# Row half of a token list on GpSimd, seven shared chunks ahead of the experts, and the first rows split in attention

## The edit

1. `in_row` is made by GpSimd, which signals `rowed_ok`; TensorE waits for both halves. Groups have five entries, so there are 26 where there were 22. `row_f` is made last of its helpers and signals `rows_ok`.
2. `FIRST` is 7 and the loads, copies and low parts of the experts' weights have new places.
3. The first two chunks' rows are loaded, and the first one split, within attention; for this the buffers `yt`, `yh`, `yl` share an area with attention's `wh`, `xt`, `xn`, `xth`, `xtl`, and the first four stores of turned rows have semaphores of their own.
4. `silu` is cut in two, and `leave` stands between `silu` and the copy of the inner values (`inner_high`).
5. In the last stage the scales of a unit follow four gathers behind (`AHEAD` was 6), and a unit is finished four steps behind its sums instead of two.

```diff
+        rows = Area(ctx, nc, "rows", 3 * 8192)
+        turned = (rows.put("yt", [P, 2, 4, CC, P], F32, 0), rows.put("yh", [P, 2, CC, 512], F32R, 8192),
+                  rows.put("yl", [P, 2, CC, 512], F32R, 16384))
...
+                if h == 1 and i == NCH:              # attention, SyncE, product_step
+                    sp.wait_ge(s["psl_full"], HALVES * NPR * 2 + 4)
+                    for n in range(2):
+                        sp.wait_ge(s[f"ynt_first{n}"], 32)
+                    for n in range(2):
+                        load_turned(sp, sems, turned[0], ynt_d, n)
...
                 at(h, i - 2, moments3)               # attention, VectorE, product_step
+                if h == 1 and i == NCH + 3:
+                    split_low(nc, ve, sems, *turned, 0)
             flow(taps_step, product_step)
...
-                at(h, i - 5, turned)                 # attention, ScalarE, product_step
+                at(h, i - 5, turned_out)
+                if h == 1 and i == NCH + 3:
+                    split_high(nc, act, sems, turned[0], turned[1], 0)
...
-FIRST = 6
+FIRST = 7
...
-GROUP = 6
+GROUP = 5
-COPY_AT = {4 + 2 * e: e for e in range(13)} | {30: 13, 32: 14, 34: 15}
-LOW_AT = {5 + 2 * e: e for e in range(13)} | {32: 13, 33: 14, 35: 15}
+COPY_AT = {4 + 2 * e: e for e in range(13)} | {36: 13, 38: 14, 40: 15}
+LOW_AT = {5 + 2 * e: e for e in range(13)} | {37: 13, 39: 14, 41: 15}
+LOAD_AT = {2 * e: e for e in range(15)} | {38: 15}
...
+            for g in range(GROUPS):                  # second stage, GpSimd
+                if g == 0:
+                    po.wait_ge(s["rows_ok"], 1)
+                if g > 1:
+                    po.wait_ge(s["taken_ok"], g - 1)
+                for j in range(g * GROUP, min(g * GROUP + GROUP, LISTS)):
+                    t, k, w = j // TOPK, j % TOPK, j % (2 * GROUP)
+                    ins = nc.gpsimd.tensor_scalar(in_row[:, w], col[:, 0:P], row_f[:, k, t:t + 1], None, ALU.is_equal)
+                ins.then_inc(s["rowed_ok"], 1)
...
-            sh.split_high(act, 0)                    # second stage, ScalarE, ahead of its loop
...
                     sh.silu(act, n, m)               # second stage, ScalarE
                     if m == 1 and n > 0:
                         leave(n - 1)
+                    sh.inner_high(act, n, m)
...
-                    v.tensor_scalar(in_row[:, w], col[:, 0:P], row_f[:, k, t:t + 1], None, ALU.is_equal)
...
             choose()                                 # second stage, VectorE, ahead of its loop
-            sh.split_low(ve, 0)
             chosen()
...
                 pe.wait_ge(s["listed_ok"], g + 1)    # second stage, TensorE, take
+                pe.wait_ge(s["rowed_ok"], g + 1)
...
-    R, AHEAD = 8, 6
+    R, AHEAD = 8, 4
...
-    finish_at = {steps[k + 2]: sums_at[at] for k, at in enumerate(steps) if at in sums_at and k + 2 < len(steps)}
+    finish_at = {steps[k + 4]: sums_at[at] for k, at in enumerate(steps) if at in sums_at and k + 4 < len(steps)}
...
                     sh.silu(act, n, m)               # last stage, ScalarE
+                    sh.inner_high(act, n, m)
```

More of the change, by code:

```diff
@@ L77, in build_program @@
         raw = low.put("graw", [P, CC, 2 * FF], F32, 0), low.put("draw", [P, FT, C], F32, 4 * CC * 2 * FF)
-        attention(nc, x, xp, wd, gw, wsh, wdn, split, raw, xn_d, yn_d, ynt_d, x2_d, ident, ones, neg_half, eps, logits, top, pb)
         sems = {n: ctx.enter_context(nc.semaphore("sh_" + n)) for n in Shared.SEMS}
-        yt = sb("yt", [P, 2, 4, CC, P])
-        turned = yt, sb("yh", [P, 2, CC, 512], F32R), sb("yl", [P, 2, CC, 512], F32R)
+        rows = Area(ctx, nc, "rows", 3 * 8192)
+        turned = (rows.put("yt", [P, 2, 4, CC, P], F32, 0), rows.put("yh", [P, 2, CC, 512], F32R, 8192),
+                  rows.put("yl", [P, 2, CC, 512], F32R, 16384))
+        attention(nc, x, xp, wd, gw, wsh, wdn, split, raw, rows, sems, turned, xn_d, yn_d, ynt_d, x2_d, ident, ones, neg_half, eps, logits, top, pb)
         so = sb("so", [P, 4, C])
@@ L156, in skewed, with attention @@
         step(i, i % 2)
-def attention(nc, x, xp, wd, gw, wsh, wdn, split, raw, xn_d, yn_d, ynt_d, x2_d, ident, ones, neg_half, eps, logits, top, pb):
+def attention(nc, x, xp, wd, gw, wsh, wdn, split, raw, rows, sems, turned, xn_d, yn_d, ynt_d, x2_d, ident, ones, neg_half, eps, logits, top, pb):
     x_blk = xp.rearrange("(h u) (b j) c -> h (u b) j c", h=HALVES, j=J)
@@ L171, in attention @@
         wl = taps_low.put("wl", [P, CC, 2 * J, HEADS], F32R, 0)
-        wh = sb("wh", [P, CC, 2 * J, HEADS], F32R)
-        xt = sb("xt", [P, 2, 2, C])
-        xn = sb("xn", [P, 2, 2, C])
+        wh = rows.put("wh", [P, CC, 2 * J, HEADS], F32R, 0)
+        xt = rows.put("xt", [P, 2, 2, C], F32, 8192)
+        xn = rows.put("xn", [P, 2, 2, C], F32, 12288)
+        xth = rows.put("xth", [P, 2, 2, C], F32R, 16384)
+        xtl = rows.put("xtl", [P, 2, 2, C], F32R, 20480)
         st = sb("st", [P, 2, 2, 6])
@@ L178, in attention @@
         shift = sb("shift", [P, 2, 2])
-        xth = sb("xth", [P, 2, 2, C], F32R)
-        xtl = sb("xtl", [P, 2, 2, C], F32R)
         mx = sb("mx", [P, 2, 2, HEADS])
@@ L209, in attention @@
             z_ok xr_in0 xr_in1 x2_ok st3_ok mv3_ok yn_ok psy_full ynt_ok psg_full lg_ok
-            x2_out0 x2_out1 yn_out0 yn_out1 ynt_out0 ynt_out1 g_in g_hi""".split()
+            x2_out0 x2_out1 yn_out0 yn_out1 ynt_out0 ynt_out1 ynt_first0 ynt_first1 g_in g_hi""".split()
         s = {n: sem(n) for n in names}
@@ L281, in store_ynt @@
                 sp.wait_ge(s["ynt_ok"], n * 2 + 2)
-                sp.dma_start(ynt_d[bass.ds(n * 2, 2)].rearrange("n p c t -> p n c t"), ynt[:, n % 2]).then_inc(s[f"ynt_out{n % 2}"], 16)
+                sp.dma_start(ynt_d[bass.ds(n * 2, 2)].rearrange("n p c t -> p n c t"), ynt[:, n % 2]
+                             ).then_inc(s[f"ynt_{'first' if n < 4 else 'out'}{n % 2}"], 16)
             def taps_step(h, i):
@@ L301, in _ @@
                 for name in ("x2_out", "yn_out", "ynt_out"):
-                    sp.wait_ge(s[f"{name}{q}"], HALVES * NCH * 8)
+                    sp.wait_ge(s[f"{name}{q}"], HALVES * NCH * 8 - (32 if name == "ynt_out" else 0))
         @block.gpsimd
@@ L553, in normal2, with turned_out @@
                                          bias=shift2[:, q, 2 + t:3 + t]).then_inc(s["yn_ok"], 1)
-            def turned(n):
+            def turned_out(n):
                 q = n % 2
                 if n > 1:
-                    act.wait_ge(s[f"ynt_out{q}"], n // 2 * 16)
+                    act.wait_ge(s[f"ynt_first{q}"], min(n // 2, 2) * 16)
+                if n > 5:
+                    act.wait_ge(s[f"ynt_out{q}"], n // 2 * 16 - 32)
                 for t in range(2):
@@ L715, in split_high, with inner_high @@
     def split_high(self, act, n):
-        act.wait_ge(self.s[f"yt_in{n % 2}"], n // 2 * 16 + 16)
-        self.nc.scalar.activation(self.yh[:, n % 2].rearrange("p c (t n) -> p t c n", t=4), self.yt[:, n % 2], ACT.Copy
-                                  ).then_inc(self.s["yh_ok"], 1)
+        split_high(self.nc, act, self.s, self.yt, self.yh, n)
     def silu(self, act, n, m):
-        f, k, g = self.size(m), m % 2, (m + FT * n) % 4
+        f, k = self.size(m), m % 2
         act.wait_ge(self.s["gu_full"], n * FT + m + 1)
         self.nc.scalar.activation(self.sg[0:f, k], self.pb[2 * k][0:f, :], ACT.Silu).then_inc(self.s["sg_ok"], 1)
+    def inner_high(self, act, n, m):
+        f, k, g = self.size(m), m % 2, (m + FT * n) % 4
         act.wait_ge(self.s["hf_ok"], n * FT + m + 1)
@@ L735, in split_low @@
     def split_low(self, ve, n):
[L736 to L739, removed]
+        split_low(self.nc, ve, self.s, self.yt, self.yh, self.yl, n)
     def gated(self, ve, n, m):
@@ L796, in products, with split_high, split_low @@
                 self.down(pe, n, m)
+def split_high(nc, act, sems, yt, yh, n):
+    act.wait_ge(sems[f"yt_in{n % 2}"], n // 2 * 16 + 16)
+    nc.scalar.activation(yh[:, n % 2].rearrange("p c (t n) -> p t c n", t=4), yt[:, n % 2], ACT.Copy).then_inc(sems["yh_ok"], 1)
+def split_low(nc, ve, sems, yt, yh, yl, n):
+    ve.wait_ge(sems["yh_ok"], n + 1)
+    nc.vector.tensor_tensor(yl[:, n % 2].rearrange("p c (t n) -> p t c n", t=4), yt[:, n % 2],
+                            yh[:, n % 2].bitcast(F32).rearrange("p c (t n) -> p t c n", t=4),
+                            ALU.subtract).then_inc(sems["yl_ok"], 1)
 def load_turned(eng, sems, yt, ynt_d, n):
@@ L866, in route_and_share @@
         names = """so_ok e_in0 e_in1 e_hi e_lo iota_ok below_ok gap_ok exp_ok both_ok sums_ok cs_ok bcol_ok turn_ok
-            listed_ok taken_ok ids_ok""".split()
+            rows_ok listed_ok rowed_ok taken_ok ids_ok""".split()
         s = {n: ctx.enter_context(nc.semaphore("r_" + n)) for n in names}
@@ L877, in load_expert @@
                 sp.dma_start(eraw[:, e % 2:e % 2 + 1], we[e:e + 1].rearrange("e p w -> p e w")).then_inc(s[f"e_in{e % 2}"], 16)
```

(14 more changed lines are left out.)

## The program it belongs to

```python
x = x + layernorm(attn(layernorm(x), w_lin))       # x: (4, 2048, 256); 31-tap windows, 16 heads
x = x + layernorm(ffn(layernorm(x), ...))

# ffn, on the N = 8192 rows of its normalised input:
shared = silu(x @ shared_w_gate.T) * (x @ shared_w_up.T) @ shared_w_down.T      # inner width 704
shared = shared * sigmoid(x @ shared_gate_w.T)
probs = softmax(x @ gate_w.T)                       # 16 experts
rw, sel = top_k(probs, 2); rw = rw / rw.sum(-1)
g, h = split(einsum('nd,edf->nef', x, w_gate_up))   # inner width 128
expert_out = einsum('nef,efd,ne->nd', silu(g) * h, w_down, combine(sel, rw))
out = expert_out + shared
```

## Baseline

| what | value |
|---|---|
| median time | 1089.03 us |
| the profiled execution, its time and its span | 1088.95 us, 1086.9 us |
| busy: TensorE, VectorE, ScalarE, GpSimd | 959.6, 861.3, 557.3, 489.6 us |
| attention's last product / first gate-up product of the shared chunks | 385.24 / 394.52 us |
| first and last start of `in_row` | 440.6 / 571.6 us |
| TensorE busy 598 to 828 us (experts) | 211.44 of 230 us |
| TensorE busy 860 to 1065 us (last stage) | 200.80 of 205 us |
| 128 gathers of the last stage on GpSimd: busy, "issue" idle before them | 146.1, 35.8 us |
| VectorE's wait in front of the first `cx` (L1414), 859.77 us | 8.98 us |

### One profiled run, no edit

The page is one execution under the profiler, slowest core; times in us unless marked ns, Lnnn a source line. Parts: engine busy times, 40 slices in busy tenths (PEclk is TensorE's granted clock), DMA queues, the critical chain, the costliest instruction groups (busy, mean ns, idle before and its releaser), DMA issues. The chain is left out here.

```text
span 1086.9 us, 27047 instructions
## 1 busy us (share of the span) xinstructions
PE 959.6 (88%) x9256; PEld 843.6 (78%) x9257; DVE 861.3 (79%) x2402; ACT 557.3 (51%) x1314; POOL 489.6 (45%) x715
## 2 busy tenths in 40 slices
PE   5998898998899768887897999999998799999995
PEld 4767787886788657766676998999987688888884
DVE  5977998797999668888885688788884578878777
ACT  5994445899144532333235455555553345554553
POOL 4452556421355400000002665566644786777762
PEclk9998999999899769899989899999999899999998
DMA  5532678633468630221123655555575465555541
GB/s 170 170 96 70 185 228 253 197 123 84 116 191 241 204 117 15 79 72 49 49 68 107 153 172 170 165 168 171 171 156 174 150 180 175 175 169 189 157 145 49
DMA packets 154723, 156.86 MB, mean 144 GB/s; under 512 B 52480, under 2 KB 134528, under 8 KB 154624
## 3 DMA queue, kind: packets, MB, share of 16 engines
q1 hardware_dynamic: 136048, 112.40, 33.5%
q0 software_dynamic: 13056, 35.67, 12.3%
q10 hardware_dynamic: 5520, 7.47, 2.3%
HBM read 91.38 MB, written 64.11 MB: 143 GB/s over the span
## 5 line engine op out<-in xcount | busy, mean ns | idle before, releaser
L806 POOL DMA_INDIRECT xg<-yn_scratch,ids x144 | 136.9, 951 | 282.9 <-DVE ids L1046 188.0
L1334 POOL DMA_INDIRECT cy<-expert_rows,slots x128 | 146.1, 1141 | 54.1 <-issue 35.8
L765 PE MATMUL bank<-yh,gh 128*128 128x512 f32 x352 | 144.8, 411 | 19.4 <-DVE s_hf L745 9.1
L647 PE MATMUL bank<-xbd,am 128*32 128x68 f32 x4096 | 138.2, 304 | 11.0 <-DMA xbd<-xn_scratch 6.6
L765 PE MATMUL bank<-yl,gh 128*128 128x512 f32 x352 | 142.3, 404 | 0.0
L765 PE MATMUL bank<-yh,gl 128*128 128x512 f32 x352 | 141.9, 403 | 0.0
L647 PEld LDWEIGHTS bank<-xbd,am 128*32 128x32 f32 x4096 | 122.8, 129 | 18.5 <-issue 8.8
L765 PEld LDWEIGHTS bank<-yh,gh 128*128 128x128 f32 x352 | 68.8, 195 | 33.8 <-DVE s_hf L745 7.9
L1208 PE MATMUL bank<-eh,xh 128*128 x288 | 94.0, 327 | 0.6 <-DVE xl L1252 0.6
L1252 DVE TENSOR_TENSOR xl<-bank,xh 128x256 fp32r<-128x256 f32 x144 | 61.1, 424 | 34.1 <-ACT xh L1234 27.0
L1234 ACT ACTIVATE xh<-bank 128x256 fp32r<-128x256 f32 x144 | 55.2, 384 | 61.5 <-PE bank L1184 61.0
(11 more groups left out here) (191 smaller groups left out, 2865.7 us busy)
## 6 DMA issues: line engine op xcount, KB each, us to landing
expert_rows<-yo SPq DMA_DIRECT2D x144, 128.0 KB, 1.8
xbd<-xn_scratch SPq DMA_DIRECT2D x128, 72.0 KB, 2.3
xt<-xp SPq DMA_DIRECT2D x32, 256.0 KB, 2.7
xn_scratch<-xn SPq DMA_DIRECT2D x64, 128.0 KB, 2.7
xr<-x SPq DMA_DIRECT2D x32, 256.0 KB, 3.6
x_scratch<-x SPq DMA_DIRECT2D x32, 256.0 KB, 3.5
yn_scratch<-yn SPq DMA_DIRECT2D x32, 256.0 KB, 3.7
ynt_scratch<-ynt SPq DMA_DIRECT2D x32, 256.0 KB, 4.4
```

What stands on the lines that cost most here:

```text
L647: ins = nc.tensor.matmul(pso[q][t][J * b:J * b + J, g * MW:(g + 1) * MW], am[:, q, g, e, side], xbd[:, q, e + side, :, g], start=(g == 0 a ...
L765: ins = self.nc.tensor.matmul(self.pb[2 * k + half][:], w[:, c, col:col + P], y[:, n % 2, c, :], start=(j == 0), stop=(j == 5))
L806: return nc.gpsimd.indirect_dma_start(out=to, out_offset=None, in_=yn_d.rearrange("n p c -> (n p) c"), in_offset=bass.IndirectOffsetOnAxis ...
L1334: nc.gpsimd.indirect_dma_start(out=y[:, r, t, j], out_offset=None, in_=yg_d, in_offset=bass.IndirectOffsetOnAxis(ap=slots[:, 2 * unit + t, ...
```

## On the chip

Faster: a run takes 2.7% less time than it did.

The kernel after takes 1059.49 us, the median of four runs of 1058.64 to 1060.57 us, against 1089.04 us for the kernel before in the same comparison: a ratio of 0.9728, with a 95% interval of 0.9713 to 0.9744. The forecast was 1067 us, 1056 to 1079. The profiled execution took 1060.0 us, its span 1058.0 us.

| part of the span (us) | before | after | difference |
|---|---|---|---|
| start to first `gated` product of the early stage | 400.7 | 402.5 | +1.8 |
| from there to the experts' first transpose, with 6 chunks before, 7 after | 197.3 | 191.3 | -6.0 |
| from there to the first `silu` of the last stage | 233.7 | 233.6 | -0.1 |
| first to last `silu` of the last stage, with 10 chunks before, 9 after | 237.9 | 212.6 | -25.3 |
| from there to the end | 17.3 | 18.0 | +0.7 |

The account below looks back on a forecast made before the run. The prediction took TensorE to bound the last stage, at 23.46 us per chunk. Its sum was 1089 - 23.5 (moved chunk) + 0 (early stage with its late start) + 2 = 1067 us, range 1056 to 1079.

Parts of the forecast that it names:

- The moved chunk: Last stage: one chunk moved ahead of the experts takes away one TensorE period of 23.46 us there, minus 23.5 us.
- The early stage: Ahead of the experts: seven chunks fit in about the time of six, from 400.7 to 598 us, counted as 0.
- a late start of 3 us: Start of the early stage: the first gated product comes about 3 us later than 400.7 us.
- 36 us ahead of the list: Early stage, steps ahead of the list: shorter waits give them about 4 us.
- 122 us for the list: Early stage: 26 smaller groups at about 4.7 us each take 122 us, where 22 groups took 131 us.
- 33 us behind it: Early stage, behind the list: eight plain steps take 33 us.
- The early split: End of attention: the split waits for ScalarE until near 381 us, so VectorE's search ends near 395 instead of 385.7.
- The last stage, waits about even: Last stage: the 9 us wait for the scales goes, but gathers hold VectorE back by 10 to 12 us.
- 1 to 2 us in the tail: End of the last stage: VectorE's tail has two more units to finish, costing 1 to 2 us.
- The way to slower: Early stage: GpSimd's 128 row comparisons take over 1.1 us each, list 26 us longer and more, 1093 us; slower, chance 0.05.

## Looking back

### Why the prediction was right in its time, and where it failed

The main cause of the 29.5 us is idle time and slow-clock time of TensorE that three parts of the change took away: the row comparisons on GpSimd, `leave` ahead of the inner copy, and the later place of the last stage's scales and finishes. For the same 9256 products TensorE was idle 127.3 us before and 108.9 us after, and busy 959.6 us before and 949.1 us after, at a mean granted clock of 0.950 and 0.961. The seventh chunk ahead of the experts, which the prediction made its largest term, gave nothing: with six chunks, list groups of six entries and everything else of the change the kernel took 1057.07 us, 0.9728 of the kernel before, the same ratio as with seven.

**The moved chunk, minus 23.5 us (the step that failed).** The prediction took one period of TensorE, 23.46 us, from the last stage and let the early stage hold the chunk for nothing. Both halves look true as spans: the last stage fell by 25.3 us and the early stage, with one chunk more, by 6.0. But they do not say what the move brings. Against the run with six chunks the seventh costs 17.9 us early and saves 13.6 us late. The room in the early stage was made by other parts: with six chunks the stage is 23.9 us shorter than before. A seventh then adds 23.2 us of busy TensorE there and fills only 5.2 us of idle time. The saving late is less than a period, as GpSimd must serve the same 128 gathers beside fewer products: with ten chunks VectorE waited for no scale and TensorE never idled, with nine VectorE waited 10.7 us for them and TensorE idled 7.8 us. That the last stage fell by nearly the forecast 23.5 us is luck: of its 25.3 us the order of the scales brought 9.8 with ten chunks, for which the forecast had about nothing, and the other 15.5 came with the chunk and the rest of the change.

**The early stage, forecast as plus or minus 0 (right in its sum, wrong in its terms).** The terms were a late start of 3 us, 36 us ahead of the list, 122 us for the list and 33 us behind it, which from 400.7 us gives 594.7; the text carried 598 as before. Measured were 1.8, 39.9, 117.0 and 34.4 us, ending at 593.8. So the sum was within 1 us, and not adding it up was 3 of the 7.5 us between the forecast and the measured time. But the 4 us that shorter waits should save ahead of the list did not come: that piece took 39.9 us before and after. And the list came out 5 us shorter than forecast by a slip in counting: its steps took 4.65 us, much as the forecast had it (4.7), but between its first entry and its last there are 25 of them and not 26. With the row comparisons back on VectorE alone the list took 133.3 us and the kernel 1075.77 us, 0.9898 of before, or 0.017 x 1089 = 18.5 us of what the change brings (14.6 us in the early stage of the two traces). With the inner copy ahead of `leave` again the kernel took 1071.22 us, 0.9861, or 14.5 us (8.1 us in the traces). These parts overlap and are not to be added.

**The clock (not in the prediction).** It counted waits only at their length. In the kernel before, 3.65 us of waiting up to 471.35 us were followed by some 3.4 us in which products of 512 columns started 0.43 us apart instead of 0.23. Six chunks took 166.3 us of busy TensorE in the early stage at a granted clock of 0.94 and 158.0 us at 0.99 when the rest of the change was in place: 8.3 us that no list of waits shows.

**The early split, plus 3 us (right in the cause, somewhat high in the size).** The prediction read from the end of attention that ScalarE is free for the split only near 381 us and that VectorE's search would stand behind it, to end near 395. ScalarE made it at 381.25 us, VectorE waited 7.58 us, and the search ended at 394.9. The first gated product came 1.8 us later than before, of which 0.4 us lie in attention's end: counted from attention's last product it was 16.8 us against 15.4. With the split put back behind the search, and the rows still loaded early, that stretch took 13.0 us and the kernel 1054.77 us, the shortest of all that were timed.

**The last stage, waits about even, and 1 to 2 us in the tail (even in sum, wrong in what was waited for and in the price).** It said that the wait for scales goes and that gathers hold VectorE back by 10 to 12 us instead. The one long wait of 9.0 us went, but in its place stood nine waits of at most 3.6 us, 10.7 us in all, and eight of them ended 0.1 us after GpSimd had made the scale, which stands behind gathers in GpSimd's order; gathered rows as such were waited for 2.5 us. TensorE waited 9.7 us there after, 9.8 before. Before, one wait was 6.9 us long and the granted clock in the first 46 us of the stage was 0.93; after, none was over 3.0 us and the clock was 1.00. So here equal waits cost less when they were short. What that left out is the size of the scales' change: done alone, with ten chunks, it takes the last stage from 237.9 to 228.1 us and the kernel to 1078.76 us, 0.9914; undone with nine chunks it makes the stage 227.4 us instead of 212.6 and the kernel 1074.07 us, 0.9856. The tail grew by 0.7 us. The period itself fell from 23.46 to 23.30 us (1.4 us over nine chunks). The order of the scales did not do it (23.47 with that alone), nor the seventh chunk (23.25 with six); which of the rest did is open.

**The way to slower (did not come).** GpSimd's comparisons would have had to take over 1.1 us each. They took 0.62 us as a rule and 0.78 on average, 97.0 us in a stretch of 123.2, and GpSimd itself waited 26.7 us for TensorE to free the buffers. The forecast's 0.3 to 0.5 us, for which no row stood, was too low, as even beside an idle VectorE they took 0.60; they were off the path all the same. "Held up by VectorE" was right in kind: 31 of the 128 took 0.80 to 2.79 us, each of them started while VectorE subtracted one SBUF tensor from another.

### What to carry to other kernels

Where a change moves work from one stage into another that has gaps, ask first what the gaps are worth when they are closed without it: if the same engine bounds both stages, the move itself brings about nothing, and here it only shifted 17.9 us against 13.6. Count a wait of the engine that bounds a stage at more than its length when the granted clock falls behind it; here several short waits cost less than one long wait of about the same sum. When an instruction is moved forward on an engine that works in order, look at what stands behind it there: the split that was to take away a wait of 7.4 us held a search of 11 us back. And when one piece of a stage is compared before and after, cut both traces at the same event, and count the steps between the cuts.

### What the runs showed of the hardware

- A comparison `tensor_scalar` of 128x128 bf16 took 617 ns on GpSimd as a median, 595 at least and 2793 at most, and 246 ns on VectorE. While GpSimd made 128 of them, the medians of VectorE's own comparisons of 144 columns were 248 and 307 ns against 249 and 309 before; in four variants with the same work on GpSimd the first of the two was 264 to 281.
- How long GpSimd's comparison took went by what VectorE ran when it started. In the kernel after, the 31 that started during a VectorE subtraction of two tensors in SBUF (`s_hl`, `s_hh`, `yl`, `el`) took 799 to 2793 ns; the other 97 took 595 to 707, with a median of 618 beside VectorE's own comparisons. The four variants with the same work on GpSimd show the same, but for one comparison of 1102 ns. The longest ones span several subtractions in a row, as this one in the kernel after:

```profile
529.28 1.21 DVE L818 TENSOR_TENSOR yl<-yt,yh 128x1024 fp32r<-128x1024 f32 x1
...
529.65 2.79 POOL L934 TENSOR_SCALAR in_row<-col,row_f 128x128 bf16<-128x128 bf16 x1 [1.33 <-PE bank L1117]
...
530.41 0.68 DVE L763 TENSOR_TENSOR s_hl<-s_hf,s_hh 128x512 fp32r<-128x512 f32 x1
...
531.02 0.95 DVE L1060 TENSOR_TENSOR el<-eraw,eh 128x768 fp32r<-128x768 f32 x1
```

- The Trainium skill, "SBUF — State Buffer", section "Who interferes with whom", has a VectorE instruction with two inputs in SBUF contend with a GpSimd instruction that reads SBUF, and `tensor_scalar` on VectorE able to hold a port pair, in some of its modes, that GpSimd then has to wait for. The trace agrees with the first (799 to 2793 ns); beside VectorE's `tensor_scalar` alone GpSimd's comparisons took at most 707 ns, so the second did not show here.
- The granted clock of the early stage followed TensorE's idle time from kernel to kernel: 0.94 with 31.0 us idle, 0.98 with 22.5 (rows on VectorE) and with 18.8 (inner copy first), 0.99 with 15.4 (six chunks) and with 10.2.
